# Low parts of the turned rows on GpSimd, and the final sum ahead of the division, in a vision layer kernel

## The edit

The low part of the turned rows for q/k, `xn_lo[0]`, is no longer written by VectorE within the row maxima. ScalarE copies each turned bank a second time, to the first two rows of `qk` in SBUF, and GpSimd subtracts the high part from this copy, after its two `x_lo` subtractions and ahead of its masks. ScalarE waits for the last use of `qk` before it copies. The first chunk, ahead of the loop, keeps the old way. And on VectorE `finish(c - 2)` now stands ahead of `divide(b)`.

```diff
--- before.py
+++ after.py
@@ -316,6 +316,7 @@
     xn_done = [event(f"xn_done{i}", 1) for i in range(2)]
     turn_done = [event(f"turn_done{i}", KD) for i in range(2)]
     xn_hi_done = [event(f"xn_hi_done{i}", KD) for i in range(2)]
+    xn_kept = event("xn_kept", KD)
     xn_lo_done = [event(f"xn_lo_done{i}", KD) for i in range(2)]
     qk_mm_done, qk_ready = event("qk_mm_done", 4), event("qk_ready", 4)
     swapped_done, times_done, rope_done = event("swapped_done", 2), event("times_done", 4), event("rope_done", 2)
@@ -893,8 +894,10 @@
                 ins = act.activation(xn0[:, t, :], h_new[:, t, :], ACT.Identity, bias=shift0[:, t:t + 1], scale=rstd[0][:, t:t + 1])
             ins.then_inc(xn_done[0].sem, 1)
 
-        def split_turned(i, n):
+        def split_turned(i, n, keep=True):
             if i == 0:
+                if keep:
+                    act.wait_ge(part2_done.sem, part2_done.all(n - 1))
 
                 if there(n - 1):
                     act.wait_ge(qk_mm_done.sem, qk_mm_done.all(n - 1))
@@ -906,6 +909,8 @@
             for k in range(KD):
                 act.wait_ge(turn_done[i].sem, turn_done[i].count(n, k + 1))
                 act.copy(xn_hi[i][:, k, :], turn_banks[i][k][:, 0:N]).then_inc(xn_hi_done[i].sem, 1)
+                if i == 0 and keep:
+                    act.copy(qk[:, k, :], turn_banks[0][k][:, 0:N]).then_inc(xn_kept.sem, 1)
 
         def keep_qk(n, m):
             act.wait_ge(qk_mm_done.sem, qk_mm_done.count(n, m + 1))
@@ -1020,7 +1025,7 @@
         keep_h(0, 1)
         normalise_front(0)
         split_x(1)
-        split_turned(0, 0)
+        split_turned(0, 0, keep=False)
         act.wait_ge(const_done.sem, const_done.count(0, CONSTS))
         for k in range(4):
             keep_qk(0, k)
@@ -1209,15 +1214,13 @@
                     row_max(c, f)
                     if ffn and f == INVERT_AT:
                         invert(b)
-                    if front and f == TURN_AT + 3:
-                        split_turned(0, n)
                 split_guard(c)
             elif ffn:
                 invert(b)
+            if late:
+                finish(c - 2)
             if ffn:
                 divide(b)
-            if late:
-                finish(c - 2)
             if front:
                 swap(n, 0)
                 swap(n, 1)
@@ -1306,6 +1309,13 @@
             at = slice(half * KF // 2, (half + 1) * KF // 2)
             pool.tensor_tensor(x_lo[:, at, :], x_raw[:, at, :], seen(x_hi[:, at, :]), ALU.subtract).then_inc(x_lo_done.sem, 1)
 
+        def split_turned(n):
+
+            for k in range(KD):
+                pool.wait_ge(xn_hi_done[0].sem, xn_hi_done[0].count(n, k + 1))
+                pool.wait_ge(xn_kept.sem, xn_kept.count(n - 1, k + 1))
+                pool.tensor_tensor(xn_lo[0][:, k, :], qk[:, k, :], seen(xn_hi[0][:, k, :]), ALU.subtract).then_inc(xn_lo_done[0].sem, 1)
+
         def mask(c, i):
 
             value = known(pool, exp_far.count(c, 2 * i + 2))
@@ -1326,6 +1336,8 @@
             if tok:
                 split_x(m, 0)
                 split_x(m, 1)
+            if front:
+                split_turned(n)
             if attend:
                 for i in range(G):
                     mask(c, i)
```

## What the kernel has to compute

```python
h = patches(x) @ W                                   # (64, 196, 256), K = 768
h = h + attn(_layernorm(h))                          # latent down and up, rotary q/k, causal softmax, Wc
h = h + ffn(_layernorm(h))                           # x @ binarize(w1).T + b1, exact gelu, @ binarize(w2).T + b2
# attn: q, k, v = (x @ W_down) @ W_up per head; half of q and k is rotated
scores = jnp.einsum('bhqd,bhkd->bhqk', q, k) * scale
att = jax.nn.softmax(jnp.where(causal, scores, -jnp.inf), axis=-1)
y = jnp.einsum('bhqk,bhkd->bhqd', att, v) @ Wc
```

## Where the time went without the edit

| | |
|---|---|
| time before, median of 3 | 1788.89 us (1783.7 to 1789.19) |
| profiled execution: time, span | 1796.01 us, 1794.3 us |
| PE (TensorE) busy | 1625.1 us, 91% |
| DVE (VectorE) busy | 1473.4 us, 82% |
| ACT (ScalarE) busy | 1016.9 us, 57% |
| POOL (GpSimd) busy | 599.6 us, 33% |
| mean granted TensorE clock | 0.973 |

### One profiled run, no edit

How to read it: one execution, slowest core, us unless ns; L and a number is a source line. 1 busy time by engine, 2 the same in 40 slices (tenths; PEclk the granted TensorE clock), 3 DMA queues, 4 the chain that set the end, 5 groups by cost and what they waited for, 6 DMA issues and landing times.

```text
span 1794.3 us, 48133 instructions
## 1 busy us (share of the span) xinstructions
PE 1625.1 (91%) x15648; PEld 1471.3 (82%) x15648; DVE 1473.4 (82%) x3174; ACT 1016.9 (57%) x2109; POOL 599.6 (33%) x647
## 2 busy tenths in 40 slices
PE   6667999999999999999999999999999999999874
PEld 6656888888888888888888888888888888888764
DVE  4556888889988888899888888998888889988843
ACT  0243666556656665566566655665666556656441
POOL 1132343334323433343234333432343334322220
PEclk9878999999999999999999999999999999999887
DMA  5234345444444454444444545444345444443411
GB/s 204 95 100 133 106 145 152 146 144 126 125 139 112 139 149 145 143 129 123 140 111 138 150 146 148 126 121 141 103 144 150 146 143 126 126 118 104 118 34 36
DMA packets 130894, 229.79 MB, mean 128 GB/s; under 512 B 34878, under 2 KB 113312, under 8 KB 119840
## 3 DMA queue, kind: packets, MB, share of 16 engines
q1 hardware_dynamic: 130848, 229.18, 43.1%
HBM read 149.22 MB, written 65.03 MB: 119 GB/s over the span
## 4 chain that ended last, share of the span: by engine, by line
PE 49%; issue 15%; DVE 13%; DMA 9%; ACT 5%; POOL 3%; SPq 2%; DVEq 1%; ACTq 0%; POOLq 0%
PE dense L542 11%; PE dense L756 6%; DMA g<-shares 5%; PE value_bank L706 3%; DVE g_hi L1193 3%; DVE g_lo L1196 3%; PE score L638 2%; PE dense L725 2%; PE score L605 2%; PE far L725 2%; PE far L638 2%; PE score L634 2%; SPq L419 2%; PE far L670 2%; DMA shares<-sums 2%
## 5 line engine op out<-in xcount | busy, mean ns | idle before, releaser
L1315 POOL TENSOR_SCALAR_AFFINE_SELECT e_far<-e_far 128x512 f32<-128x512 f32 x256 | 169.0, 660 | 524.1 <-ACT e_far L936 524.0
L936 ACT ACTIVATE e_far<-far 128x392 f32<-128x392 f32 x352 | 166.3, 501 | 123.1 <-PE far L670 123.0
L1307 POOL TENSOR_TENSOR x_lo<-x_raw,x_hi 128x1176 fp32r<-128x1176 f32 x62 | 165.8, 2695 | 203.1 <-ACT x_hi L871 203.1
L1112 DVE TENSOR_REDUCE negmax<-score 98x2 f32<-98x392 f32 (+1 forms) x384 | 199.0, 551 | 18.6 <-PE score L638 18.6
L1300 POOL TENSOR_TENSOR rstd<-shifted,minus_half 98x4 f32<-98x4 f32 x64 | 75.0, 1172 | 416.6 <-DVE shifted L1064 416.6
L1112 DVE TENSOR_REDUCE negmax<-far 98x2 f32<-98x392 f32 (+1 forms) x384 | 203.2, 556 | 5.7 <-PE far L638 0.4
L1321 POOL TENSOR_SCALAR_AFFINE_SELECT e_near<-e_near 68x272 f32<-68x272 f32 x256 | 201.1, 785 | 0.0
L756 PE MATMUL dense<-g_hi,sign 128*128 128x392 f32 x512 | 195.0, 381 | 0.2
L542 PE MATMUL dense<-x_hi,tok_hi 128*128 128x392 f32 x384 | 141.0, 367 | 42.6 <-DVE h L1202 32.8
L756 PE MATMUL dense<-g_lo,sign 128*128 128x392 f32 x512 | 173.6, 339 | 0.0
L946 ACT ACTIVATE xn<-dense,b,alpha 128x392 f32<-128x392 f32 x64 | 43.4, 678 | 186.4 <-PE dense L756 186.4
(11 more groups left out here) (173 smaller groups left out, 4962.7 us busy)
## 6 DMA issues: line engine op xcount, KB each, us to landing
x_raw<-x_in SPq DMA_DIRECT2D x32, 1176.0 KB, 6.0
parts_kept<-part SPq DMA_DIRECT2D x192, 196.0 KB, 2.9
q_stack<-parts_kept SPq DMA_DIRECT2D x192, 196.0 KB, 3.6
k_stack<-parts_kept SPq DMA_DIRECT2D x192, 196.0 KB, 3.4
h_kept<-h_new SPq DMA_DIRECT2D x32, 392.0 KB
g<-o_sums SPq DMA_DIRECT2D x256, 49.0 KB, 2.2
g<-shares SPq DMA_DIRECT2D x128, 98.0 KB
h_now<-h_kept SPq DMA_DIRECT2D x32, 392.0 KB
```

Source lines behind the costliest of these rows:

```text
L936: act.activation(e_far[:, i % E_SLOTS, 2 * pair:2 * pair + 2, :].rearrange("k h q -> k (h q)"), far_banks[(2 * i + pair) % 3][:, 0:2 * T], ...
L1112: dve.tensor_reduce(negmax[:, heads, 2 * image + qt], max_banks[f % 4][0:Q, 0:count * keys].rearrange("q (h k) -> q h k", h=count), AX.X, ...
L1307: pool.tensor_tensor(x_lo[:, at, :], x_raw[:, at, :], seen(x_hi[:, at, :]), ALU.subtract).then_inc(x_lo_done.sem, 1)
L1315: pool.affine_select(out=tile, in_=tile, compare_op=ALU.is_ge, fill=0.0, base=0, pattern=[[0, 4], [1, P]], channel_multiplier=-1).then_inc ...
```

## Expected

The prediction took TensorE as the engine nearly always at work, with its idle time to be won. From 1789 us it took 33 and 8 to reach 1748, gave back 5, and predicted 1753 us, 8 in 10 between 1737 and 1778.

## Timing with the edit

The edit saved 1.7% of the run time.

| | before | after |
|---|---|---|
| median of 4 runs | 1789.04 us | 1757.62 us (1757.0 to 1758.82) |
| ratio, 95% interval | | 0.9831 (0.981 to 0.9851) |
| span of the profiled execution | 1794.3 us | 1755.7 us |
| mean granted TensorE clock | 0.973 | 0.975 |

A forecast was written before the change was run, and what follows sets the result against it.

The forecast's parts named there:

- 33 us won: First token matmul: putting the final sum ahead of the division removes nearly all of TensorE's 32.8 us wait; 33 us.
- 8 us won: Score phase: two subtractions taken off VectorE shorten the fills' 22.5 us wait for row maxima by 8 us.
- 5 us given back: VectorE's chain of q/k starts no earlier and then partly holds the residual sum; 5 us lost.
- the division end 0.3 us later: VectorE's division, now behind the sum, ends some 0.3 us later; its reader, the output projection, comes 10 us after.
- way to a slower kernel: GpSimd's subtractions come late or slow VectorE; q/k waits an extra 1 us per chunk, about 1815 us; slower 0.06.
- 0.9 from the long ones: GpSimd's two subtractions of 392: at x_lo's 2.3 ns an element they take 1.8 us together and fit before q/k.

## Review

### Why the prediction was right in its sum and wrong in two of its small terms

The forecast was 1753 us (1737 to 1778), and 1757.6 us was measured, from 1789.0. The kernel works through 32 chunks of 2 images, with a period of 51.2 us before and 50.1 after. The forecast added three terms: 33 us won because TensorE's token matmul no longer waits for VectorE's final sum, 8 us won by taking two subtractions off VectorE in the score phase, and 5 us given back further on.

**The main cause: TensorE no longer stops for the final sum.** With the final sum put ahead of the division and nothing else changed, the kernel took 1762.6 us beside 1792.4 (ratio 0.9835, 0.9814 to 0.9856); both changes together gave a ratio of 0.9831 (0.981 to 0.9851). Before, the first token matmul of a chunk (the patch projection) needed the `dense` bank that the final sum reads, the sum stood behind the division and its two splits, and TensorE waited 32.8 us in 28 chunks for it. After, no such wait is left, and the token matmul starts 1.28 us earlier in the chunk. The forecast took 33 us for this, read from that wait, and the step was right. In 28 chunks 1.28 us make 36 us, 3 more than the wait: the matmul right behind the stop was also a longer one, 0.45 us before and 0.34 us in its place after, and the busy time of its group fell from 141.0 to 137.3 us. In one chunk before, the turning (TensorE's transposition of the FFN output) that the sum needs ended at 887.47, and VectorE started the division at 887.42, after 0.60 us of waiting for the shares, and the sum only at 890.02. In one chunk after, the sum starts at 869.70, the division at 870.90 without a wait, and the first token matmul at 872.10, right behind the last q/k matmul. The exchange costs VectorE nothing, since the sum fills the time in which it had stood idle for the shares: its rotation of q and k, behind both, starts 5.62 us after TensorE's turning of the row maxima, from which events of a chunk are counted here, and 5.95 before.

The forecast had the division end 0.3 us later than before. As medians from the turning of the maxima, its last split ends 0.9 us later (4.82 us before, 5.69 after), because the division had started at 2.14 us and now starts at 3.02. The size was off, and it cost nothing: the output projection comes more than 10 us later.

**Wrong: 8 us for taking two subtractions off VectorE in the score phase.** With only the low parts moved to GpSimd the kernel took 1792.8 us beside 1792.4 (ratio 0.9997, 0.9981 to 1.0012), no gain. The forecast saw that TensorE's fills of the score banks waited 22.5 us for VectorE's row maxima and took a third of it. With only the low parts moved, that wait was 23.4 us, and with both changes 23.2. It lies at the beginning of the phase: over all chunks, 21.3 of the 22.5 us fall within 3 us of the first row maximum. In one chunk TensorE waits for a maximum 0.6 us after VectorE has started the first one, while the subtractions stood 8.3 us behind that start (879.87 against 871.55), where no fill waited. There TensorE has pieces of the FFN between its fills and sets the pace itself, and VectorE's new free time appears as waits of VectorE for TensorE's fills: 18.6 us before, 35.2 with only the low parts moved. In a chunk with both changes, first VectorE with one of its new waits, then TensorE with its old one:

```profile
904.39 1.03 DVE L1117 TENSOR_REDUCE negmax<-score 98x4 f32<-98x392 f32 x2
...
913.61 1.04 DVE L1117 TENSOR_REDUCE negmax<-score 98x2 f32<-98x392 f32 x2 [0.35 <-PE score L639]
```

```profile
905.00 0.29 PE L635 MATMUL score<-mask_bf,ident_bf 98*98 98x196 bf16 x1 [0.16 <-DVE negmax L1117]
```

What the subtractions gave is 0.10 us of the period of 50.1 us, about 3 us in all by the trace (50.20 us with the exchange alone, 50.10 with both), too little for the ratios to tell apart.

**Wrong: the reason for the 5 us given back.** The forecast let VectorE's chain of q and k hold the residual sum, which stands behind it. The first half of that sum did start only 0.15 us earlier in the chunk, but its second half came 0.97 us earlier, just as the output projection did, so this hold cost TensorE nothing. What was given back was lost ahead of that, between the first exponential and the output projection, where TensorE fills the transposed scores, ScalarE takes exponentials and GpSimd masks them, in a far tile (128 keys) and a near tile (68 keys) each time. The forecast had no term for the masks. TensorE needs 9.89 us there instead of 9.48. Its lead over the kernel before, 1.28 us at the token matmul and 1.38 at the first exponential, is 0.97 at the output projection. That loss is the same with the exchange alone, and so does not come from the new GpSimd or ScalarE work. The masks of GpSimd now start 1.4 us earlier and VectorE's rotation only 0.3 us earlier, so they meet at other places. First VectorE and GpSimd before, then after:

```profile
894.11 0.56 DVE L1148 TENSOR_TENSOR qk<-qk,turned 128x392 f32<-128x392 f32 x1
...
898.62 0.63 POOL L1315 TENSOR_SCALAR_AFFINE_SELECT e_far<-e_far 128x512 f32<-128x512 f32 x1
...
900.91 0.75 POOL L1321 TENSOR_SCALAR_AFFINE_SELECT e_near<-e_near 68x272 f32<-68x272 f32 x1
...
901.80 0.54 PE L706 MATMUL value_bank<-e_far,values 128*32 128x196 f32 x8 [0.15 <-POOL e_near L1321]
```

```profile
876.46 0.75 POOL L1331 TENSOR_SCALAR_AFFINE_SELECT e_near<-e_near 68x272 f32<-68x272 f32 x1
876.84 1.37 DVE L1153 TENSOR_TENSOR qk<-qk,turned 128x392 f32<-128x392 f32 x1
877.16 0.63 POOL L1325 TENSOR_SCALAR_AFFINE_SELECT e_far<-e_far 128x512 f32<-128x512 f32 x1
...
879.41 1.00 DVE L1165 TENSOR_TENSOR qk<-qk,part 128x784 f32<-128x784 f32 x1
...
879.71 1.19 POOL L1325 TENSOR_SCALAR_AFFINE_SELECT e_far<-e_far 128x512 f32<-128x512 f32 x1
...
881.36 1.67 DVE L1175 TENSOR_TENSOR part<-qk,part 128x784 bf16<-128x784 f32 x1
...
882.15 1.16 POOL L1331 TENSOR_SCALAR_AFFINE_SELECT e_near<-e_near 68x272 f32<-68x272 f32 x1
...
883.45 0.54 PE L707 MATMUL value_bank<-e_far,values 128*32 128x196 f32 x8 [0.56 <-POOL e_near L1331]
```

Before, the first addition of the rotation took 0.56 us, after 1.37. The fourth far mask took 0.63 us before and 1.19 after. The fifth near mask took 0.75 us before and 1.16 after, where it falls into a VectorE subtraction (881.36 to 883.03), and it is the one that TensorE's fifth weighing waits for, 0.15 us before and 0.56 after: 0.41 us more, as much as the phase grew. The lengths of the addition and of these masks are the same as medians over the chunks. Over the span the masks took 386.6 us instead of 370.1. TensorE's waits for near masks went from 13.8 to 23.4 us with both changes and to 24.5 with the exchange alone, and stayed at 13.0 with only the low parts moved. With VectorE's rotation and splits cut to 8 of 392 columns every near mask took 0.42 to 0.45 us (0.42 to 1.16 with the work whole), TensorE came from the first exponential to the output projection in 9.19 us instead of 9.89, and of its waits for near masks 0.8 us was left. That the two engines hold each other up here, and TensorE with them, is shown by this; that the 0.4 us by which the phase grew is this and nothing else rests on the waits, since no run moved the masks by themselves. The Trainium skill, in "SBUF — State Buffer", section "Who interferes with whom", says that a VectorE instruction with two SBUF inputs contends with a GpSimd instruction that reads SBUF, and that the later one waits until the first is through. The trace agrees: the far mask at 879.71 began 0.30 us behind a subtraction of two SBUF operands, which took 1.00 us, and ended 0.49 us after it. The addition at 876.84 began while a near mask ran and was held for longer than that one mask: the far mask directly behind, at 877.16, kept its 0.63 us, and the addition ended 0.42 us after it.

**The forecast's way to a slower kernel did not come about.** It was that GpSimd's subtractions come late, or slow VectorE beside them, and that the q/k projection waits. GpSimd's two subtractions stood behind `x_lo` as feared, but were done 2.9 us before q/k needed them, and VectorE's row maxima beside them kept their length (551 and 556 ns a piece on average before, 554 and 558 after).

The sum by the measured sizes, per chunk: 1.28 us won at the final sum, 0.3 lost on the way to the output projection, among the masks, and 0.1 won in the score phase, so 1.08 us; in the 28 chunks that had the wait this makes 30 us of the 31 measured. Over 28 chunks, 36 us were won at the final sum where the forecast had 33, 3 in the score phase where it had 8, and 8 were lost where it gave back 5. That the total came within 5 us is in part luck: the forecast had 5 us too much for the score phase and gave back 3 too little, the 3 too little for the final sum made up for some of it, and what it gave back had another cause than it named.

### What to carry to other kernels

Where an engine that is nearly always at work waits for a small step of another, look at what stands ahead of that step in the other's order: here a division that was needed only 10 us later could go behind it, all the more as it was itself waiting for a transfer. Before work is taken off an engine for the sake of a wait, see where in the phase that wait lies: a wait of 22.5 us at the start of each phase gave nothing to work removed from its middle. And a lead won by one engine moves its followers against the others' work: here a quarter of it was lost again, since masks and two-operand instructions met at new places.

### What the runs showed of the hardware

GpSimd's subtraction of 128x392 took 1.02 us each, where the forecast had 0.9 from the long ones (2.70 us for 1176 elements, 2.3 ns each); the short ones cost 2.6 ns an element. GpSimd's masks and VectorE held each other up: a far mask took 0.63 us with VectorE's work cut down and 1.19 us behind a VectorE subtraction of two SBUF operands, and a VectorE addition that began during one mask was held for the next one too (1.37 us instead of 0.56), while VectorE's row maxima, with one operand, from PSUM, were not slowed by GpSimd's `x_lo` subtractions, which ran beside them for 5 us in each chunk.
